# A gated delta rule in chunks of 64 tokens instead of 32, on one core of a Trainium2 chip

## The diff under test

Chunks have 64 tokens. Two heads lie in columns and two sequences in the two halves of the partitions, so K and V are turned 64 tokens at a time by products with the full identity. The solve stays one of 32x32 blocks: the two diagonal blocks of each 64x64 matrix are solved as before, and the block between them is `-X2 B X1`, made by two sets of small products (`cross_first`, `cross_second`) with copies on ScalarE behind each. The gate scalars are computed by 64 tokens, the bound's terms are turned on TensorE (`z_turned`) instead of VectorE, `y` is computed per chunk in two parts, and tokens are stored with the two 32-token halves apart, so the later stages read and write them in that order. All lists of places are new. Core of the diff:

```diff
-TRI32, AFTER32 = range(2)
+UPTO, AFTER = range(2)
 CH = 32
+CW = 2 * CH
 NCH = T // CH
-HC = NCH // 2
+NCW = T // CW
+HC = NCW // 2
...
-            for bp in range(BP):
-                for c in range(NCH):
-                    for h in range(2):
-                        for b2 in range(2):
-                            t0 = (2 * bp + b2) * T + c * CH
-                            last = nc.tensor.matmul(pz[quad(h, b2), bp, c, :], logit[:, t0:t0 + CH],
-                                                    ident[0:2 * H, h:2 * H:2], start=True, stop=True)
+                for c in range(NCW):
+                    for b2 in range(2):
+                        t0 = (2 * bp + b2) * T + c * CW
+                        last = nc.tensor.matmul(pz[rows64(b2), bp, c, :], logit[:, t0:t0 + CW], ident[0:2 * H, 0:2 * H],
+                                                start=True, stop=True)
...
+            def join(u):
+                act.wait_ge(s_tt, 2 * u + 2)
                 for b2 in range(2):
+                    last = nc.scalar.activation(TT[quad(b2, 1)], TTx[quad(b2, 1)], ACT.Identity)
+                last.then_inc(s_tc, 1)
...
+            def keep_cross(u):
+                act.wait_ge(s_xp, u + 1)
+                act.wait_ge(s_xz, u + 1)
+                for b2 in range(2):
+                    last = nc.scalar.activation(XTz[quad(b2, 0), u % 2, :, CH:], chunks(pair(AT_X), CH)[quad(b2, 0)],
+                                                ACT.Identity, scale=-1.0)
+                last.then_inc(s_x2, 1)
...
+            def solve_matrix(u, h):
+                dve.wait_ge(s_kk, 2 * u + h + 1)
+                dve.wait_ge(s_D, 2 * u + h + 1)
                 if u:
-                    dve.wait_ge(s_xt, u)
-                nc.vector.tensor_tensor(flat(TT[:]), flat(pair(u, AT_KK)), flat(Dd[:]), ALU.mult).then_inc(s_tt, 1)
+                    dve.wait_ge(s_x2, u)
+                    dve.wait_ge(s_wp, 2 * u)
+                kk = chunks(pair(AT_KK[h]), CW)
+                for s, to in enumerate((TT, TTx)):
+                    at = slice(s * CH, (s + 1) * CH)
+                    last = nc.vector.tensor_tensor(to[:, h * NCW:(h + 1) * NCW, :], kk[:, :, at], Dd[:, h, :, at], ALU.mult)
+                last.then_inc(s_tt, 1)
...
+            def rows_of_x(u):
+                dve.wait_ge(s_sub, 62 * (u + 1))
+                if u:
+                    dve.wait_ge(s_wp, 2 * u)
+                nc.vector.transpose(Xn[:].rearrange("p c s -> p s c"), X.rearrange("p t s -> p s t")).then_inc(s_xn, 1)
+
+            def decayed_x(u, h):
+                dve.wait_ge(s_x2, u + 1)
+                nc.vector.tensor_tensor(XTg[h], XTz[:, u % 2, h * NCW:(h + 1) * NCW, :],
+                                        wide(gtok[:, u * NCH + h * NCW:u * NCH + (h + 1) * NCW], NCW, CW),
                                         ALU.mult).then_inc(s_xg, 1)
...
-                for c in range(8 * i, 8 * i + 8):
-                    for h, b2 in HEADS:
-                        last = nc.tensor.matmul(chunks(pair(u, at[hf]), DH)[quad(h, b2), c, :],
-                                                src[rows64(h), b2, here(hf * HC + c)], ident[rows64(h), rows64(h)],
-                                                start=True, stop=True)
+                for c in range(4 * i, 4 * i + 4):
+                    for b2 in range(2):
+                        last = nc.tensor.matmul(chunks(pair(at[hf]), P)[rows64(b2), c, :], src[:, b2, here(hf * HC + c)],
+                                                ident[:], start=True, stop=True)
...
+            def cross_first(it, i):
+                u = it
                 if i == 0:
-                    pe.wait_ge(s_xg, u + 1)
+                    pe.wait_ge(s_xn, u + 1)
+                    pe.wait_ge(s_A, 2 * it + 2)
+                for n in range(16 * i, 16 * i + 16):
+                    for b2 in range(2):
+                        last = nc.tensor.matmul(chunks(pair(AT_P), CH)[quad(b2, 1), n, :], TTx[quad(b2, 0), n, :],
+                                                Xn[quad(b2, 0), n, :], start=True, stop=True)
+                if i == 1:
+                    last.then_inc(s_p1, 1)
...
             def state_into_u(tc, c):
-                pe.wait_ge(s_st, (NCH - 1) * tc + c)
+                pe.wait_ge(s_xv, (NCW - 1) * tc + c)
                 pe.wait_ge(s_wt, 2 * tc + c // HC + 1)
                 for h, b2 in HEADS:
-                    last = nc.tensor.matmul(u_block(c, h, b2), WT[rows64(h), tc % 2, b2, here(c)],
+                    last = nc.tensor.matmul(u_ps(c)[rows64(b2), h, :], WT[rows64(h), b2, here(c)],
                                             S[rows64(h), c % SLOTS, b2, :], start=False, stop=True)
                 last.then_inc(s_u, 1)
...
             def state_sum(tc, c):
-                if c % 8 == 0:
-                    pe.wait_ge(s_kd, 4 * tc + c // 8 + 1)
-                pe.wait_ge(s_ue, NCH * tc + c + 1)
-                for h, kh in HEADS:
-                    last = nc.tensor.matmul(ps[quad(h, kh), 1, 0:2 * DH], ktok[rows64(h), tc % 2, c, here(kh)],
-                                            U[rows64(h), c % KEPT].rearrange("p b v -> p (b v)"), start=True, stop=True)
+                if c % 4 == 0:
+                    pe.wait_ge(s_kd, 4 * tc + c // 4 + 1)
+                pe.wait_ge(s_ue, NCW * tc + c + 1)
+                for h, b2 in HEADS:
+                    last = nc.tensor.matmul(s_ps(b2)[rows64(h)], ktok[rows64(b2), tc % 2, c, rows64(h)],
+                                            U[rows64(b2), c % KEPT, h, :], start=True, stop=True)
                 last.then_inc(s_s, 1)
...
+                    if prep and c == 12:
+                        taps_qv(u, 3, (2,))
+                        attention(u, 0)
+                        turn_norm(u)
+                        turn_x(u)
                     if prep and c == 13:
-                        turn_z(tb, 1)
-                    if prep and c == 14:
-                        scalars(u)
+                        attention(u, 1)
+                        rows_of_x(u)
```

More of the change, by code:

```diff
@@ L273, in _ @@
                                      pa[0:2 * H, g % 2, :], ACT.Sigmoid, bias=bias[:, 0:1]).then_inc(s_a, 1)
[L274 to L277, removed]
+            act.wait_ge(s_p, B * GH + 1)
+            for bp in range(BP):
+                last = nc.scalar.activation(by_turn(bt[:], bp), by_head(pz[:, bp, :, H:]), ACT.Sigmoid)
@@ L301, in _ @@
+            dve.wait_ge(s_m, 5)
         @block.tensor
@@ new lines, in _ @@
+                if u < TURNS:
+                    masked_logs(u, 1)
+                if u + 1 < TURNS:
+                    masked_logs(u + 1, 0)
+                if u < TURNS:
+                    mask_decay(u)
+                    clear_x(u)
+                if tb >= 0:
+                    bound_terms(tb, 0)
+                if u < TURNS:
+                    solve(u)
+                if tb >= 0:
+                    bound_terms(tb, 1)
+                if u < TURNS:
+                    decay_k(u, 0)
+                    decay_k(u, 1)
+                    decay_k(u, 2)
+                    decay_k(u, 3)
@@ L813, in _ @@
                 chain, prep, next_k = 0 <= tc < TURNS, 0 <= u < TURNS, u + 1 < TURNS
[L814 to L815 removed]
+                for c in range(NCW):
+                    if chain and c < NCW - 1:
                         state(tc, c)
[L817 to L819 removed]
+                    if tb >= 0 and c == 0:
                         update_max(tb, 3)
[L821 removed]
+                    if 1 <= tc <= TURNS and c == 1:
+                        turn_y(tc - 1, 1)
+                    if prep and c == 2:
+                        solve_matrix(u, 0)
+                    if prep and c == 3:
+                        solve_matrix(u, 1)
+                    if prep and c == 4:
+                        turn_matrix(u)
+                    if prep and c == 5:
+                        scalars(u)
+                    if chain and c == 5:
+                        update_max(tc, 0)
+                    if prep and c == 5:
+                        taps_qv(u, 0, (0,))
+                    if prep and c == 6:
+                        taps_qv(u, 0, (1,))
+                        taps_qv(u, 0, (2,))
+                    if chain and c == 6:
+                        update_max(tc, 1)
+                    if tb >= 0 and c == 7:
@@ L829, in _ @@
+                    if chain and c == 10:
+                        turn_y(tc, 0)
+                    if prep and c == 10:
+                        taps_qv(u, 2, (0,))
+                        taps_qv(u, 2, (1,))
+                        taps_qv(u, 2, (2,))
                     if prep and c == 11:
-                        solve_matrix(u)
+                        taps_qv(u, 3, (0,))
+                        taps_qv(u, 3, (1,))
                     if prep and c == 12:
-                        turn_matrix(u)
@@ L943, in products, with decay_logs @@
-            def products(u, at, other, i, s_done):
```

(171 more changed lines are left out.)

901 lines of the change are left out of this document (417 added, 484 removed).

## The computation

```python
q = silu(causal_conv(x @ Wq)); k = silu(causal_conv(x @ Wk)); v = silu(causal_conv(x @ Wv))
k = k / max(norm(k), 1e-12)
alpha = sigmoid(h @ Wa.T + ba); beta = sigmoid(h @ Wb.T + bb)
def step(S, xs):                       # S: (B, H, 64, 64), one step per token
    kt, vt, qt, at, bt = xs
    v_old = einsum('bhij,bhj->bhi', S, kt)
    dS = (vt - at[..., None] * v_old)[..., :, None] * kt[..., None, :]
    S = clip(at * S + bt * dS, -5.0, 5.0)
    return S, einsum('bhij,bhj->bhi', S, qt)
```

## Baseline

| what | value |
|---|---|
| time, median of 3 runs | 2644.65 us (2639.88 to 2646.47) |
| the profiled execution's own time | 2630.55 us |
| its span | 2629.0 us |
| PE, PEld busy | 1979.5 us (75%), 1374.9 us (52%) |
| DVE, ACT, POOL busy | 1537.5 (58%), 755.5 (29%), 1048.3 us (40%) |
| mean granted TensorE clock | 0.855 of full speed |

### Its profile

The page is one execution under the profiler, slowest core; times in us unless marked ns, Lnnn a source line. Parts: engine busy times, 40 slices in busy tenths (PEclk is TensorE's granted clock), DMA queues, the critical chain, the costliest instruction groups (busy, mean ns, idle before and its releaser), DMA issues. The chain is left out here.

```text
span 2629.0 us, 99729 instructions
## 1 busy us (share of the span) xinstructions
PE 1979.5 (75%) x44934; PEld 1374.9 (52%) x44934; DVE 1537.5 (58%) x2555; ACT 755.5 (29%) x1461; POOL 1048.3 (40%) x1379
## 2 busy tenths in 40 slices
PE   3557777778777777677777877777638997699995
PEld 3235455455554554545445554455527886566553
DVE  4344756758557575665765657667447875644332
ACT  0232323323233232332323223233104441322221
POOL 0033535516436154361543625445114440255553
PEclk7777979978889798888988879889659997799998
DMA  2010011110111101111011110111044322444443
GB/s 90 12 34 19 25 31 31 29 31 19 31 38 27 27 25 31 31 33 28 19 34 35 27 27 19 31 31 28 17 167 154 113 104 73 169 87 85 80 83 49
DMA packets 79868, 133.18 MB, mean 51 GB/s; under 512 B 14697, under 2 KB 53097, under 8 KB 78257
## 3 DMA queue, kind: packets, MB, share of 16 engines
q1 hardware_dynamic: 63538, 98.82, 12.4%
q0 software_dynamic: 15904, 27.93, 5.8%
HBM read 86.85 MB, written 39.85 MB: 48 GB/s over the span
## 5 line engine op out<-in xcount | busy, mean ns | idle before, releaser
L697 DVE SCALAR_TENSOR_TENSOR d_S<-d_S,gamma_chunk,d_ps 128x64 f32<-128x64 f32 x960 | 229.3, 285 | 460.4 <-PE d_ps L1048 454.5
L903 PE MATMUL d_ps<-hT,d_w 128*128 128x512 f32 x768 | 425.2, 661 | 15.0 <-DMA d_cw<-convp_in 7.9
L533 ACT ACTIVATE d_U<-d_ps 128x128 f32<-128x128 f32 x512 | 141.8, 277 | 915.7 <-PE d_ps L1039 912.4
L1048 PE MATMUL d_ps<-d_U,d_ktok 64*32 64x128 f32 x3968 | 239.3, 311 | 128.7 <-ACT d_U L533 117.8
L628 POOL TENSOR_TENSOR d_TT<-d_TT,d_tmp 128x31 f32<-128x31 f32 (+15 forms) x496 | 278.0, 560 | 38.8
L623 POOL TENSOR_TENSOR d_tmp<-d_Tq,d_TT 128x31 f32<-128x31 f32 (+15 forms) x496 | 260.5, 525 | 81.6 <-DVE d_TT L764 43.9
L674 DVE SCALAR_TENSOR_TENSOR d_qk<-d_ps,d_cw,d_qk 128x1023 f32<-128x1023 f32 (+2 forms) x192 | 243.7, 1276 | 27.7 <-ACT d_qk L497 23.1
L1039 PEld LDWEIGHTS d_ps<-d_S,d_WT 64*32 64x32 f32 x3968 | 91.1, 113 | 284.7 <-DVE d_S L697 209.4
L1039 PE MATMUL d_ps<-d_S,d_WT 64*32 64x64 f32 x3968 | 173.6, 244 | 70.5 <-DVE d_S L697 55.4
L643 POOL TENSOR_TENSOR d_Z<-d_um,d_kmax 128x512 f32<-128x512 f32 x64 | 67.0, 1068 | 367.5 <-DVE d_fm L736 367.5
L1048 PEld LDWEIGHTS d_ps<-d_U,d_ktok 64*32 64x32 f32 x3968 | 90.5, 114 | 225.3 <-ACT d_U L533 188.0
(11 more groups left out here) (216 smaller groups left out, 3845.6 us busy)
## 6 DMA issues: line engine op xcount, KB each, us to landing
d_qg<-gamma_scratch SPq DMA_DIRECT2D x64, 256.0 KB, 4.7
y_scratch<-d_yT SPq DMA_DIRECT2D x256, 64.0 KB, 1.8
y<-y_scratch SPq DMA_DIRECT2D x8, 2048.0 KB, 8.2
d_arow<-ab_scratch SPq DMA_DIRECT2D x128, 64.0 KB, 2.2
m_w<-w_in SPq DMA_DIRECT2D x16, 512.0 KB, 9.5
xs<-x_in SPq DMA_DIRECT2D x4, 1024.0 KB, 7.9
x<-x_in SPq DMA_DIRECT2D x8, 512.0 KB, 9.3
rows_scratch<-gates SPq DMA_DIRECT2D x4, 1024.0 KB, 11.5
```

The costliest lines, as they stand in the source:

```text
L533: nc.scalar.activation(U[:, c % KEPT].rearrange("p b v -> p (b v)"), u_ps(c), ACT.Identity).then_inc(s_ue, 1)
L697: last = nc.vector.scalar_tensor_tensor(out=S[:, (c + 1) % SLOTS, b2, :], in0=S[:, c % SLOTS, b2, :], scalar=gC[:, b2, tc * NCH + c:tc * N ...
L903: return nc.tensor.matmul(dst[:, g, :], w[:, m % 2, n, dc, :], hT[:, dc, at:at + G], start=(dc == 0), stop=(dc == DC - 1))
L1048: last = nc.tensor.matmul(ps[quad(h, kh), 1, 0:2 * DH], ktok[rows64(h), tc % 2, c, here(kh)], U[rows64(h), c % KEPT].rearrange("p b v -> p ...
```

## Forecast, written ahead of the run

The prediction took the ordered preparation, solve and VectorE's work behind it, to bound each turn at 89 us; savings of 305 + 38 + 8, about 350 us, gave 2295, set at 2280 us, range 2120 to 2410.

## Measured

Faster: a run takes 6.1% less time than it did.

The changed kernel took 2482.23 us (median of 4, 2471.22 to 2499.04) against 2644.93 before: a ratio of 0.939, 95% interval 0.934 to 0.945. It is faster by 163 us, where 365 had been forecast, and it lies outside the range of 2120 to 2410.

What follows compares the result with a forecast made beforehand.

Steps and rivals of the forecast that it cites:

- the stretch behind the solve: Recurrence, from solve's end to the next matrix: VectorE's ordered work 28 us plus 9 for other work, 37 us.
- A turn of 89 us: Recurrence: preparation, no longer the chunk chain, ends last; 39 + 13 + 28 + 9 us, 19 us less than before.
- The direction: Whole kernel: faster, with chance 0.91; 0.03 within 0.3%, 0.06 slower.
- the solve: Row substitutions on GpSimd in each turn: not halved, still 31 rows, 39 us.
- matrix to first substitution: Preparation in each turn: 10 us becomes 13 with a doubled matrix product, the join copy and the turning.
- VectorE's work behind the solve: In-order transposes, decayed X and attention, V scaling, K taps, decayed Q, key maxima and half the bound: 28 us.
- The rival that was named: Recurrence: chain queued behind turned X and cross block stalls until W; turn 110 us, end about 2660; slower had chance 0.06.
- The count of turns: Recurrence: 19 us less in each of sixteen turns, 305 us in all.
- the lone last turn: Chunk chain alone behind the last preparation: steps halved from 32 to 16, saving about half of 80 us, 38 us.
- The small terms: Outside the turns: smaller products for the gate scalars may save 8 us; later stages stay as they are.

## Looking back

### Why the prediction was wrong: right direction, half of the gain

**The main cause of the outcome.** The kernel became faster because two stretches of each turn of the recurrence became shorter by 7.1 and 6.6 us, and it gained only about half of what was forecast because the stretch behind the solve still took 45.8 us and not 37. A turn of the recurrence, from one turned X (VectorE's transpose of the solved X) to the next, fell from 108.4 to 98.1 us. Fifteen such turns make 154 us; the rest of the kernel took back 10 of them, as the profiled executions differ by 144. VectorE turned X 0.4 us behind the end of the solve, where it had been 7.5, and from there to the matrix that the next solve works on it took 45.8 us, where it had been 52.4. In the first of these stretches, two scalings of V used to stand in front of turned X in VectorE's order, in every one of the 15 turns, and waited 4.4 us a turn for V's turning on TensorE; in the new lists they stand behind turned X. The first of the two in one turn, in which the solve had ended at 962.2 us; the second followed at 968.62 and turned X at 969.76:

```profile
965.12 1.23 DVE L796 TENSOR_TENSOR d_Vp<-d_ps,d_n 128x1024 f32<-128x1024 f32 x1 [1.97 <-PE d_ps L966]
```

In the second, 12.9 steps of the chain over the chunks lay between turned X and the matrix, and now 4.9 (copies of U, mean of the turns). Against these, the way from the matrix to the first substitution grew from 9.7 to 14.6 us. So part of the gain came with the new order and not with the larger chunk as such. This is read from the two traces; no run put one of these back alone. On TensorE the gain is all idle time, 25.2 us a turn before and 13.0 after. Its busy time did not fall, 83.2 before and 85.1 after at nearly the same mean granted clock (0.87 and 0.86), though its matmul records fell from 2582 to 1441 a turn. A turn of 89 us, as forecast, would leave only 4 us of TensorE idleness.

**What held.** The direction. Three of the forecast parts were near: the solve 37.3 us for 39, matrix to first substitution 14.6 for 13, and VectorE's work behind the solve 29.3 us busy for 28. The last is partly luck: 5.1 of the 29.3 are steps of the chain, which the sum did not hold, so the pieces that it named took 24.2.

**The step that failed: the length of the stretch behind the solve.** The prediction took VectorE's ordered work (28 us) for the path from the end of the solve to the next matrix and added 9 us for cross block, W and two chunk steps, 37 in all. It measured 45.8, and this is nearly all of the 9 us by which the turn was longer than forecast. VectorE's order was not the path: with the key maxima, scans and a maximum cut to a fraction (4.3 us less VectorE time), the stretch stayed at 45.7 us and the turn fell by 0.2. VectorE sat idle in it for 16.5 us, 45.8 less 29.3, where 9 had been put down. TensorE was busy in 39.6 of the 45.8 us, with the next turn's K projections (four matmuls each, by the medians 5.4 us at a granted clock of 0.68 and 3.7 at 1.00), V's turning (5.4), the cross block, W, and decay logs (3.6 in one turn). Neither the K projections nor V's turning had a term of their own in the sum.

The trace shows two parts. From turned X to the end of the second K projection it is 29.4 us, and TensorE is busy in 26.4 of them. From there to the matrix it is 16.3 us: the second half of K's convolution on ScalarE and VectorE (5.2), then the second half of W, which waits for it, the decay logs and the first chunk steps of the next turn. In the runs that cut the solve, VectorE, or the Q and V projections the second part stayed between 16.0 and 16.4 us, and the stretch moved with the end of that projection. Cuts on TensorE did shorten it: to 43.8 us with half of the contraction left out of the Q and V projections, to 43.7 with half left out of the K projections.

**What paces the turn, as far as the runs show it.** Not the solve alone: with 4 of its 31 rows left out it was 6 us shorter and the turn 98.4. Not VectorE alone, as above. Half of the contraction left out of the K projections gave 2.7 us a turn, as much as TensorE's busy time fell; of the Q and V projections 3.1, about half of the 5.9 by which it fell. With the latter and the short solve together the turn was 94.9, no better than with the projections alone at 95.0. The cross block gave least: without it TensorE was busy 3.9 us less, and the turn fell by 0.8 only, which one execution does not tell from nothing. Of what was saved in front of the second K projection, 2.2 us reached its start and 1.0 its end, as its four matmuls took 5.25 us instead of 3.67 at a lower clock (0.70 instead of 1.00, medians); the part behind it took 1.0 us more, at 0.86 instead of 0.92. So hardly anything reached the matrix, 45.7 us behind turned X instead of 45.8. Why TensorE's idle 13 us a turn don't shrink, and 12.5 to 16.1 us were left in every run, was not tried further; it stays open.

**The rival that was named.** The way to a slower kernel was a chain that, queued behind turned X and the cross block, stalls until W is done, so that the turn reaches 110 us. The stall is there: the last two copies of U of a turn's chain lie 24.4 us apart (mean; 19.4 before), and in the turn shown the last one starts right behind ScalarE's copy of the first half of W, 20 us after its product on TensorE (811.73 us). But the turn was 98.1 us, and without the cross block the stall was still 22.8 us.

**The count of turns.** The sum took 19 us off each of sixteen turns; only fifteen lie between the first and the last turned X, so 19 us of the forecast had no turn to come from.

**The second term that was mis-sized: the lone last turn.** It was to save 38 us and saved 1 (82 to 81 us from the last turned X to the last U). Two things ate the halving. The last chain had its first U at 1718.3 us, 33 us behind the last turned X, where before it had been 12, since the longer preparation (cross block, V, which stood in front of turned X before, and W) has to finish first. And a step grew from 2.26 us (70.2 us for 31) to 3.16 (47.5 for 15). Two things go with this, and no run parts them: the granted clock, 0.54 instead of 0.62 in these stretches, and the order. The seed product, which opens the next chunk's U, now waits for the state update, so that the product with the state starts 1.37 us behind the update's start instead of 0.53. In the code this wait is new, and U and the state sum now lie in the same two PSUM banks. The Trainium skill, page "PSUM — Partial Sum Buffer", section "PSUM bank collisions raise a hardware error", says that TensorE may not write a bank and quadrant while another engine reads it; the wait in the code is what that asks for, and no run here takes it away.

**The small terms.** The gate scalars' products fell from 512 records to 128 and their exponentials came 9 us earlier (121.5 us for 130.4). The 8 us forecast did not reach the end: the first turned X stood at 213.6 us, where it had stood at 213.2. The block now stores its rows in eight transfers instead of four and waits for them, and the first projection started 5.7 us earlier (132.6 us for 138.3); the rest was lost from there to the first substitution, 43.9 us instead of 38.0. The stages behind the recurrence and the bound's tail took some 11 us more, which the prediction had as nothing.

### What to carry to other kernels

Before a loop's new length is forecast from one engine's order, add up every engine's busy time in one pass of it: here 83 us of TensorE stood in a turn that was to be 89, and fewer, larger matmuls did not lower it. A stretch in which several engines hand work to each other is read by cutting each in turn; a cut that gives nothing says that something else ends at the same time or later (6 us of solve, no gain). A chain of half as many steps is not half as long if its step grows (2.26 to 3.16 us) and it starts later (33 us behind the last turned X instead of 12).

### What the hardware showed that was not expected

- TensorE's granted clock gave back part of a saving, that of the cross block left out. At 1.00, the 2.4 GHz level, after a stretch with TensorE busy 10.9 of 11 us, four matmuls of 128x512 took 3.67 us; at a mean of 0.69, between that and the 1.2 GHz level, after 7.1 busy of 10, they took 5.29. The Trainium skill, page "TensorE: Matmul & The Clock Gate", section "What's actually happening", names two levels, the upper when the engine is busy; these rows agree with it.
- Fewer records were not less TensorE time. The products of K with K and of K with Q went from 8192 records of 32 columns to 4096 of 64, each making a block four times as large, and their busy time from 110.0 to 192.3 us.
- A ScalarE copy of 32 partitions by 1024 took as long as one of 128 by 1024 (1.01 to 1.05 us against 1.02), so the join and the cross-block copies, each made as two instructions of 32 partitions, took 2.0 to 2.1 us.
